# The second sort's last 95 scatters issued beside the first node update, and the edge columns as a stage of their own

## The edit

The indirect DMAs of the tiles 784 to 878 (95 of them) leave `sort_and_sum`; its VectorE copies their payloads and addresses into two column arrays that are free then. GpSimd issues them during update0, one after another, without waits. GpSimd's elementwise work of update0 goes: x and the bias are added by two further matmuls in PSUM, and gain, shift and residual are done by VectorE. The payload's way back into columns, keys and flags leaves update0 and becomes the stage `columns_of_edges`, between update0 and attend1, with nothing beside it. Its four small loads of neighbouring keys move from ScalarE's to SyncE's queue, and the column transposes have three PSUM buffers for one.

```diff
+TAIL = (R - 14) * G
...
 class Order:
+    def tail(self):
+        n = TD - TAIL
+        return (self.weight[:, 0:4 * n].rearrange("p (t f) -> p t f", f=4), self.rel[:, 0:n].bitcast(I32))
...
-                for t in range(ET, TD):
+                for t in range(ET, TAIL):
                     if t % G == 0:
                         pool.wait_ge(at_ready, t // G - EG + 1)
                     pool.indirect_dma_start(
...
-                sp.wait_ge(scattered, 16 * (TD - ET))
+                sp.wait_ge(scattered, 16 * (TAIL - ET))
...
+                dve.wait_ge(at_ready, LG)
+                dve.tensor_copy(tail_pay, pay[:, TAIL:TD, :]).then_inc(tail_kept, 1)
+                dve.tensor_copy(tail_at, at_i[:, TAIL:TD]).then_inc(tail_kept, 1)
                 dve.wait_ge(added, 1 + T)
+                dve.wait_ge(tail_kept, 2)
...
-def node_pass(nc, c, name, acc, x, k, rows_of=None):
+def node_pass(nc, c, name, acc, x, k, beside=None):
...
+                if two:
+                    sp.wait_ge(scattered, 16 * (TD - TAIL))
...
-                        if "w" in k:
-                            mm = pe.matmul(ps_y[:, q, :], tile, k["w"], start=True, stop=True)
+                        if two:
+                            pe.matmul(ps_y[:, q, :], tile, k["w"], start=True, stop=False)
+                            pe.matmul(ps_y[:, q, :], c.ident[:], of(m)[:, q, :], start=False, stop=False)
+                            mm = pe.matmul(ps_y[:, q, :], c.ones[0:1, :], bias[0:1, :], start=False, stop=True)
...
-            if bias is not None:
+            if two:
                 @block.gpsimd
                 def _(pool):
-                    def with_bias(m):
...
-                    def gain(m):
...
+                    for t in range(TD - TAIL):
+                        pool.indirect_dma_start(
+                            beside.payload, bass.IndirectOffsetOnAxis(ap=tail_at[:, t:t + 1].bitcast(U32), axis=0),
+                            tail_pay[:, t, :], None).then_inc(scattered, 16)
...
+                    if two:
+                        dve.tensor_copy(y[:, m % 3], ps_y[:, 0:CB, :]).then_inc(used, 1)
...
+                def gain(m):
+                    hm = h[:, m % 3]
+                    dve.wait_ge(h_ready, CB * (m + 1))
+                    dve.tensor_tensor(hm, hm, per_tile(k["g"], CB), ALU.mult).then_inc(gained, 1)
+                    dve.wait_ge(gained, 2 * m + 1)
+                    dve.tensor_tensor(hm, hm, per_tile(k["be"], CB), ALU.add).then_inc(gained, 1)
+                    dve.wait_ge(gained, 2 * m + 2)
+                    if m >= 3:
+                        dve.wait_ge(normed, CB * (m - 2))
+                    dve.tensor_tensor(y2[:, m % 3], hm, of(m), ALU.add).then_inc(y2_ready, 1)
...
+def columns_of_edges(nc, c, o):
...
+            @block.sync
+            def _(sp):
+                sp.dma_start(rows[:].rearrange("r w f -> r (w f)"),
+                             o.payload.rearrange("(r w) f -> r (w f)", w=W)).then_inc(rows_in, 16)
...
+                sp.wait_ge(flags_ready, 1)
+                sp.dma_start(o.flags.rearrange("(g r) f e -> r g (f e)", r=R),
+                             flags[:].rearrange("r g f e -> r g (f e)")).then_inc(flags_out, 16)
...
+            @block.scalar
+            def _(act):
+                act.dma_start(tiles[:].rearrange("r g e f -> r g (e f)"),
+                              o.payload.rearrange("(g r e) f -> r g (e f)", r=R, e=P)).then_inc(tiles_in, 16)
+                for n, to in enumerate((o.other[:, 0:T], o.weight[:], o.rel[:])):
+                    act.wait_ge(rows_turned, n + 1)
+                    act.copy(to.rearrange("p (r g) -> p g r", g=G), ps_t[n][:, 0:G, 0:R]).then_inc(columns_ready, 1)
+                act.wait_ge(columns_ready, 3)
...
+                starts_of_tiles()
+                runs()
+                first_runs()
+                last_runs()
...
+        columns_of_edges(nc, c, by_dst)
         attend(nc, c, by_dst, "attend1", xl_table, LW, xr_table, LW, acc, H1,
```

More of the change, by code:

```diff
@@ L694, in sort_and_sum @@
         ps_sum, ps_al = st.ps("sum", [P, 2, 8, P]), st.ps("al", [P, 2, 512])
+        tail_kept = st.sem("tail_kept")
+        tail_pay, tail_at = o.tail()
         al_ready, pads_placed, x_back = st.sem("al_ready"), st.sem("pads_placed"), st.sem("x_back")
@@ L2385, in _ @@
                 act.wait_ge(out, 1)
-def node_pass(nc, c, name, acc, x, k, rows_of=None):
-    o = rows_of
+def node_pass(nc, c, name, acc, x, k, beside=None):
     two = "g" in k
@@ L2411, in node_pass @@
                                             for n in ("var_ready", "rs_ready", "shift_ready"))
-        if bias is not None:
+        if bias is not None and not two:
             xb = st.sb("xb", [P, 2, CB, D])
@@ L2424, in node_pass @@
             stored = st.sem("stored")
[L2425 to L2438, removed]
+        if two:
+            scattered = st.sem("scattered")
+            tail_pay, tail_at = beside.tail()
         of = lambda m: x[:, m * CB:(m + 1) * CB, :]
@@ L2444, in _ @@
             def _(sp):
[L2445 to L2455, removed]
                 for m in range(NC):
@@ L2496, in turn @@
                         pe.wait_ge(xt_ready, m)
-                    elif o is not None:
-                        pe.wait_ge(columns_ready, 3)
                     for q in range(CB):
@@ L2512, in products @@
                         mm.then_inc(produced, 1)
[L2514 to L2523, removed]
                 for t in ticks:
@@ L2527, in _ @@
                         products(t - lag - 2)
-                    if o is not None and 0 <= t - 1 < 3:
-                        turn_rows(t - 1)
                     if tables and 0 <= t - lag - 1 < NC:
@@ L2551, in turned_back @@
                     act.copy(xt[:, m % 2], ps_t[:, 0:CB, :]).then_inc(xt_ready, 1)
[L2553 to L2567, removed]
                 for t in ticks:
@@ L2570, in _ @@
                         root(1, t - 2)
-                    if o is not None and 0 <= t - 1 < 3:
-                        columns(t - 1)
                     if tables and 0 <= t - lag - 1 < NC:
@@ L2585, in _ @@
                             normalize(0, t, of(t), y[:, t % 3], normed)
-            if bias is not None:
+            if two:
                 @block.gpsimd
                 def _(pool):
-                    def with_bias(m):
+                    for t in range(TD - TAIL):
+                        pool.indirect_dma_start(
+                            beside.payload, bass.IndirectOffsetOnAxis(ap=tail_at[:, t:t + 1].bitcast(U32), axis=0),
+                            tail_pay[:, t, :], None).then_inc(scattered, 16)
+            elif bias is not None:
+                @block.gpsimd
+                def _(pool):
+                    for m in range(NC):
                         if m >= 2:
@@ L2641, in residue @@
                         dve.wait_ge(h_ready if two else normed, CB * (m - 2))
-                    dve.tensor_tensor(y[:, m % 3], ps_y[:, 0:CB, :], xb[:, m % 2] if bias is not None else of(m),
-                                      ALU.add).then_inc(used, 1)
+                    if two:
+                        dve.tensor_copy(y[:, m % 3], ps_y[:, 0:CB, :]).then_inc(used, 1)
+                    else:
+                        dve.tensor_tensor(y[:, m % 3], ps_y[:, 0:CB, :], xb[:, m % 2] if bias is not None else of(m),
+                                          ALU.add).then_inc(used, 1)
                     dve.wait_ge(used, m + 1)
@@ new lines, in _ @@
+                for t in ticks:
+                    if two and 0 <= t - 2 < NC:
+                        dve.wait_ge(y2_ready, t - 1)
+                        statistics(1, t - 2, y2[:, (t - 2) % 3])
+                    if 0 <= t < NC:
+                        residue(t)
+                    if two and 0 <= t - 1 < NC:
+                        gain(t - 1)
+                    if tables and 0 <= t - lag - 2 < NC:
+                        tables_out(t - lag - 2)
+                    if two and 0 <= t - 2 < NC:
+                        shifted(1, t - 2)
+                    if 0 <= t < NC:
+                        shifted(0, t)
@@ new lines, in columns_of_edges, with _ @@
+def columns_of_edges(nc, c, o):
+    with stage(nc, f"edges_{o.name}") as st:
+        rows = st.sb("rows", [R, W, 4])
+        rel, rel_ones = st.sb("rel", [R, W]), st.sb("rel_ones", [R, 8, P], BF16)
+        flat = st.sb("flat", [R, W], BF16)
+        base_i = st.sb("base_i", [R, 8], I32)
+        tiles = st.sb("tiles", [R, G, P, 4])
+        before, after = st.sb("before", [R, G]), st.sb("after", [R, G])
+        key, new = st.sb("key", [R, G, P]), st.sb("new", [R, G, P])
+        flags, seed = st.sb("flags", [R, G, 4, P]), st.sb("seed", [R, G, P])
+        ps_t = [st.ps(f"t{n}", [P, 8, P]) for n in range(3)]
+        (rows_in, tiles_in, edged, rel_ready, flat_ready, based, base_out, base_in, rels_out, scanned, flags_ready,
```

(73 more changed lines are left out.)

## The program it belongs to

```python
edge_index = jnp.stack([src, dst])
x = _layernorm(x + _L0_gnn_ref(x, edge_attr_3, edge_weight1, ..., edge_index))   # attention, segments by src
x = _layernorm(x + _L1_gnn_ref(x, ..., src, dst))                                # attention, segments by dst
x = _layernorm(x + _L2_gnn_ref(x, edge_index, ...))                              # attention, batch norm, relu
x = _layernorm(x + _L3_gnn_ref(x, edge_index, edge_weight, ...))                 # two graph convolutions
```

```python
out = out.reshape(n, HID) @ Wo.T + bo
h = x + out
mu = jnp.mean(h, axis=-1, keepdims=True)
var = jnp.mean(jnp.square(h - mu), axis=-1, keepdims=True)
return (h - mu) / jnp.sqrt(var + LN_EPS) * ln_g + ln_b
```

## Where the time went without the edit

| | |
|---|---|
| time, median of 3 runs | 11249.25 us (11237.5 to 11251.31) |
| the profiled execution's own time | 11254.49 us |
| its span | 11252.7 us |
| busy, share of the span | PE 51%, VectorE (DVE) 46%, ScalarE (ACT) 19%, GpSimd (POOL) 54% |
| scatters of `payload_dst` in `sort_and_sum`, L713 | 585, mean 973 ns; idle before them 570.8 us, of it 385.4 us for VectorE's addresses |
| granted TensorE clock, mean | 0.633 |

### Its profile

How to read it: one execution, slowest core, us unless ns; L and a number is a source line. 1 busy time by engine, 2 the same in 40 slices (tenths; PEclk the granted TensorE clock), 3 DMA queues, 4 the chain that set the end, 5 groups by cost and what they waited for, 6 DMA issues and landing times. The chain is left out here.

```text
span 11252.7 us, 124019 instructions
## 1 busy us (share of the span) xinstructions
PE 5790.9 (51%) x32444; PEld 5107.7 (45%) x32444; DVE 5221.2 (46%) x16881; ACT 2130.6 (19%) x4701; POOL 6058.1 (54%) x6231
## 2 busy tenths in 40 slices
PE   6555555777761366652555554365653333333333
PEld 5444444666761255542555554355552333333333
DVE  7455554444455266662455555244444333333334
ACT  1111111111111255541334333111111000000000
POOL 2555554555557554544444442455652666656664
PEclk8655556767675566666777776555555565565666
DMA  1000003555541134433333333233321222221111
GB/s 32 9 8 9 9 3 111 169 171 174 170 141 31 46 102 101 105 87 94 92 92 93 93 92 42 57 63 65 66 55 30 45 47 47 46 51 46 46 47 46
DMA packets 994448, 797.39 MB, mean 71 GB/s; under 512 B 425298, under 2 KB 867712, under 8 KB 993760
## 3 DMA queue, kind: packets, MB, share of 16 engines
q1 hardware_dynamic: 538308, 378.36, 12.9%
q0 software_dynamic: 211104, 354.07, 12.8%
q10 hardware_dynamic: 244600, 60.13, 2.4%
HBM read 696.34 MB, written 95.58 MB: 70 GB/s over the span
## 5 line engine op out<-in xcount | busy, mean ns | idle before, releaser
L1677 PE MATMUL conv_ps_sum<-conv_hot,conv_rows 128*128 128x128 f32 x3528 | 751.3, 388 | 1597.0 <-DVE conv_hot L1611 957.6
L1677 PEld LDWEIGHTS conv_ps_sum<-conv_hot,conv_rows 128*128 128x128 f32 x3528 | 685.0, 291 | 1661.4 <-DVE conv_hot L1611 1034.8
L582 POOL DMA_INDIRECT payload_src<-load_src_pay,load_src_at_i x879 | 898.0, 1022 | 857.0 <-DVE load_src_at_i L546 602.8
L1795 POOL DMA_INDIRECT attend_rows<-xl_table,dst_other x879 | 829.6, 944 | 891.1 <-DVE attend_msg L2027 614.0
L1139 POOL DMA_INDIRECT scores_rows<-kv_table,scores_idx x882 | 843.3, 956 | 719.9 <-DVE scores_prod L1249 318.3
L1582 POOL DMA_INDIRECT conv_rows<-x_table,dst_other x879 | 836.6, 952 | 637.1 <-issue 245.6
L1795 POOL DMA_INDIRECT attend_rows<-h_table,dst_other x879 | 830.6, 945 | 633.3 <-issue 236.1
L1582 POOL DMA_INDIRECT conv_rows<-conv_table,dst_other x879 | 837.2, 952 | 464.7 <-issue 248.4
L1624 DVE TENSOR_TENSOR acc<-acc,conv_ps_sum 128x128 f32 x1008 | 291.9, 290 | 1692.0 <-DMA x_table<-x_nodes 817.5
L1855 PE MATMUL attend_ps_x<-attend_win,attend_hot_t 128*128 128x136 f32 (+1 forms) x3528 | 759.7, 323 | 415.2 <-DMA attend_win<-a_table 158.3
L713 POOL DMA_INDIRECT payload_dst<-place_dst_pay,place_dst_at_i x585 | 569.3, 973 | 570.8 <-DVE place_dst_at_i L857 385.4
(11 more groups left out here) (469 smaller groups left out, 14840.6 us busy)
## 6 DMA issues: line engine op xcount, KB each, us to landing
attend_win<-xr_table SPq DMA_DIRECT2D x882, 68.0 KB
scores_win<-q_table ACTq DMA_DIRECT2D x882, 64.0 KB
spill<-scores_rows SPq DMA_DIRECT2D x126, 448.0 KB
place_dst_rows<-spill SPq DMA_DIRECT2D x126, 448.0 KB
attend_rel_all<-rel_flat_dst SPq DMA_DIRECT2D x252, 224.0 KB
place_dst_key_all<-key_rows_dst SPq DMA_DIRECT2D x84, 448.0 KB
x_nodes<-early_keys SPq DMA_DIRECT2D x42, 448.0 KB
place_dst_low_all<-low_rows_dst SPq DMA_DIRECT2D x84, 224.0 KB
```

The costliest lines, as they stand in the source:

```text
L582: pool.indirect_dma_start(o.payload, bass.IndirectOffsetOnAxis(ap=at_i[:, t:t + 1].bitcast(U32), axis=0), pay[:, t, :], None).then_inc(sca ...
L1677: mm = pe.matmul(ps_sum[:, g % near, j, :], rows[:, g % deep, j, :], hot[:, g % near, j, :], start=True, stop=True)
L1795: pool.indirect_dma_start(rows[:, g % RING, t % G, :], None, table, bass.IndirectOffsetOnAxis(ap=o.other[:, t:t + 1].bitcast(U32), axis=0) ...
```

## Forecast, written ahead of the run

VectorE, not GpSimd, was taken to bound the sort's end; 120 us of scatters just fit beside a 128 us node update. Terms -8 - 16 + 44 gave +20 us, plus a likely 35 us stall; prediction 11305 us, range 11235 to 11385.

## On the chip

Change in run time: +0.81%.

The changed kernel took 11334.4 us (median of 8 runs, 11321.4 to 11351.7) against 11242.1 us before (8 runs on the same chip): ratio 1.0081, 95% interval 1.0070 to 1.0092. It is 92 us slower (79 to 103).

The account below looks back on a forecast made before the run.

Parts of the forecast that it names:

- The stall: Node update: back-to-back scatters starve the other engines, losing 40 to 80 us; a little over even odds, 35 us taken.
- after its first 30 to 50 us: Node update: the point after which the stall, if it came, would lose some 40 to 80 us more.
- The sort's gain: End of the second sort: 8 us allowed for less DMA traffic beside the row loads.
- time to spare: End of the second sort: GpSimd waits for VectorE's addresses and does not bound; VectorE adds sums 11 us longer.
- the strongest way to a faster kernel: Sort's last 21 steps save 2 us each and no stall comes: 11225 us; faster was given 0.14.
- The node update without contention: Node update: VectorE loses some 35 us and gains about 22, so about 128 us; 95 scatters need 120 beside it.
- The new stage: Serial edge columns: payload about 18, starts, runs and scans about 17, flags to next load 8.1: about 44 us.
- its own sum: Whole change: -8 - 16 + 44 = +20 us without contention, with 35 us as the likely stall besides.
- the 8.1 us that the old arrangement already paid: New stage: time from the issue of the flags to the next stage's first load, part of its 44 us.

## Review

### Why the prediction had the direction right and four sizes wrong

**The main cause.** The change costs 92 us because 95 scatters, issued every 1.26 us without a break, bring the node update to a stop: twice no engine but GpSimd worked, for 37 and for 54.5 us. In both holes VectorE waits for sums that TensorE has long made, and the update of the semaphore that tells it so is recorded 37.1 and 65.3 us late. With the scatters put back into the sort and the rest of the change kept, the stage fell from 274.4 to 163.6 us, 102.3 of the 110.8 us in its first three blocks. With the same 95 scatters ten to a block it took 186.7 us and the whole was 0.19% (0.08 to 0.30%) slower than before, for 0.81%. With 46 of them back to back it took 203.5 us, and with 46 spaced by a GpSimd pass 183.3 us and no hole. So what counts most is that no gap is left, and not that GpSimd is busy: GpSimd doing elementwise passes for 130 us opened no hole.

**The stall, forecast as 35 us from the early scatters of the sort before.** The prediction saw that beside scatters issued back to back the other engines of the old sort had almost stopped (VectorE busy 5.4 us of 60). It gave the same for the new stage a little over even odds and 40 to 80 us, and put 35 us into the sum. It came, and cost 102 us. The step that failed is the weighting: the old rows showed the engines down to a tenth of the time for as long as the scatters lasted, and nothing in the new stage broke the row of scatters. A stall of some 120 us less the first 20 us was there to be read; "after its first 30 to 50 us" was too late, since here and with 46 scatters the hole opened after some 20 us.

**What VectorE waits for in a hole.** For the semaphore that TensorE's last product of a block raises. The trace records the updates of semaphores too, and where no scatters run beside, this one is recorded 0.01 to 0.02 us after the end of the product, in all ten blocks. In the changed kernel TensorE ended the second block's sums at 4878.6 and the third's at 4926.0; the updates are recorded at 4915.69 and 4991.30, 37.1 and 65.3 us later, and VectorE goes on 0.02 and 0.09 us after them. In the kernel with 46 scatters back to back the late one is 40.1 us behind, in the one with bursts of ten two are 8.9 and 9.0 us behind, and with 46 spaced scatters none is. VectorE's steps between the two holes show the same on a small scale. Each waits for the one before it on its own engine, which with GpSimd idle takes under 0.05 us; here it took 5.2, 5.9 and 1.2 us:

```profile
4921.39 1.06 DVE L2562 BATCH_NORM_STATS2 update_stats<-update_y 128x6 f32<-128x128 f32 x5
4927.62 0.45 DVE L2566 BATCH_NORM_AGGREGATE update_mv<-update_stats 128x2 f32<-128x6 f32 x5 [5.16 <-DMA x_nodes<-early_lows]
4933.92 0.18 DVE L2568 TENSOR_SCALAR update_ve<-update_mv 128x5 f32<-128x5 f32 x1 [5.86 <-DMA x_nodes<-early_lows]
4935.32 0.19 DVE L2569 RECIPROCAL update_inverse<-update_ve 128x5 f32<-128x5 f32 x1 [1.22 <-DVE update_ve L2568]
```

So the holes are late semaphore updates. Why they are late stays open; as the ends of products are modelled in the trace, it cannot tell an update that TensorE gave late from one that arrived late. DMA was hardly used; the view of 4878 to 4907 in the first hole holds only scatter packets, at a busy share of 0.03:

```profile
DMA packets 736, 0.05 MB, mean 2 GB/s; under 512 B 736, under 2 KB 736, under 8 KB 736
...
q0 software_dynamic: 736, 0.05, 2.7%
```

And the second hole outlasted the scatters: their last packet started at 4981.2, and no DMA packet of any queue follows until the update at 4991.30. No run separates the scatters' packets and completions from GpSimd's work of issuing them.

A rival reading is that the engines lacked instructions. The Trainium skill says in "Runtime: NRT & Kernel Launch", Instruction fetch mechanics, that each engine's stream is refilled in blocks of 16 KiB over a DMA queue and that this is mostly hidden. The traces do not bear this rival out. One packet of an instruction queue lands in the first hole, at 4908.3, 7 us before VectorE goes on; the next is at 4993.4, 2 us after the second hole has ended; and the hole of the kernel with 46 scatters, which ended at 4987.9, has none from 4936.8 to 5000.4. In "DMA: Bandwidth & Descriptors", Queues, rings and completion order, the Trainium skill says that a DMA engine goes round its queues a packet at a time. These holes neither support nor contradict that, since no row shows another queue with work waiting.

**The sort's gain, forecast as 8 us.** It was 45.8 us. The prediction saw that the last scatter waits for VectorE and concluded that GpSimd had time to spare. It had, and its scatters slowed the others all the same: without scatters 100 us held 15 steps for 11, at 146 GB/s for 96. The last 21 steps took 141.8 us for 190.8, and 192.3 with the scatters put back. The prediction named 2 us a step for 21 steps as the strongest way to a faster kernel, and that is what the sort gave; the same scatters took more back in the next stage. The whole stage took 1353.6 us before and 1360.2 to 1368.2 in three other kernels with all scatters in it, 1307.8 and 1308.1 without 95 of them, and 1336.4 and 1339.7 without 46.

**The node update without contention, forecast as 128 us.** With nothing on GpSimd it took 163.6 us. The prediction counted what VectorE gains and loses and left out TensorE, which got two more fp32 matmuls for each of 50 tiles. At a granted clock of 0.50 to 0.59 for the first 100 us, three such products take 1.87 us a tile, and a block took 10.4 us in its first part and 12 to 17 once the table products joined. With residual and bias added by VectorE instead, the stage took 128.8 us: the missed term is 35 us. That 128.8 matches the forecast's 128 is partly luck, since this kernel has one VectorE pass a block more than the forecast counted, 8 us in all.

**The new stage, forecast as 44 us.** The edge columns as a stage of their own took 34.7 us, and 34.0 to 35.8 in six other kernels. The payload was there after 10 us, not 18, and the flags went out at 26.8 us, since VectorE's passes ran at 1.1 us where they had taken up to 2.3 us beside GpSimd's work:

```profile
5143.44 1.80 DVE L2705 TENSOR_TENSOR edges_dst_rel<-edges_dst_rows 126x896 f32<-126x896 f32 x1
...
5151.21 1.08 DVE L2714 TENSOR_TENSOR edges_dst_new<-edges_dst_key 126x889 f32<-126x889 f32 x1
```

**The sum.** Sort -45.8, first three blocks +102.3, the rest of the node update 8.5 for the clock and 11.8 (163.6 less 151.8) for matmuls and VectorE's passes less what left the stage, edge columns +34.7: +111.5 us, in the profiled executions. The forecast's terms over the same stretches were -8 for the sort, 128 for the node update and 35 for the stall and 44 for the new stage where 151.8 had been, which is +47; its own sum said +55, as it left in the 8.1 us that the old arrangement already paid. Against the measured -45.8, 163.6, 110.8 and 34.7 the terms are off by -38, +36, +76 and -9. That the time came out near the forecast is thus in part luck: the first and the last hide 47 of the 111 us by which the middle two were too small. The times give +92 (79 to 103). The stretches that the change does not touch were shorter by 40 us in that execution, and the size of the stall may differ from run to run; the 20 us between the two figures are not resolved.

### What to carry to other kernels

An engine that is idle half the time is not free if what it issues holds up the others. Before moving a row of small indirect DMAs beside other work, look in the old trace for a place where they already ran back to back, see what the others did there, and charge the new stage with that for the whole length of the row. Issue them in short groups tied to the other work's progress. And when work leaves one engine, add up the time of every engine that receives it, at the clock that the stage is granted.

### What the runs showed of the hardware that was not expected

- Beside 46 or 95 scatters of 128 rows of 16 bytes, one every 1.26 us, semaphore updates between the compute engines came late: after some 20 us, single ones of TensorE by 37 to 65 us, for 0.01 to 0.02 us without scatters. All work of the stage stopped for 37 to 55 us, at a DMA busy share of 0.03. One scatter every 2.9 us did not do this; groups of ten left holes of 9 to 10 us.
- The last update of that kind came 10 us after the scatters' last packet, with no DMA packet in between.
- In such a wait the profile can name as releaser a load that landed long ago; the product that was truly waited for had ended 37 us before.
- The same scatters at one in 2 us on average cost the sort some 2.3 us a step: 49 us over its last 21 steps.
- GpSimd's elementwise passes over 128x640 stretch VectorE's passes with two SBUF inputs from 825 to about 2040 ns. The Trainium skill states such contention in "GPSIMD Engine Reference", Key points (the SBUF interfaces are shared with VectorE, for instructions with two SBUF inputs); the trace agrees. VectorE's copy out of PSUM kept its 825 ns.
